# One stream for the second layer's attention, wider gaps between its hand-overs, and a two-wide sum of the gathered rows

## The chip, the cores and the metric

The kernel runs on one NeuronCore of a Trainium2 chip. The metric is the device time of one execution in microseconds (us). PE is the matrix engine, DVE the vector engine, ACT the scalar engine, POOL the engine that issues the gathers, SP the engine that issues the other transfers. All data are float32.

## The reference

The input is x, 4 sequences of 750 frames with 23 features. In short:

```
h = batchnorm(relu(windows_of_5_frames(x) @ W + b))                  # 4 x 746 x 128
h = h + attention0(layernorm(h))   # 8 heads of 16, rotary, causal, some keys hidden, softmax
h = h + memory(layernorm(h))       # per head: top 8 of 128 keys twice, top 8 of the 64 pairs;
                                   # 64 rows a token gathered from two tables of 16384 x 128:
                                   # gelu(row_down . x) * softmax, times row_up, summed
h = h + attention1(layernorm(h))   # depthwise conv, 8 heads; softmax over the top 16 keys only
h = h + experts(layernorm(h))      # router over 8, the best 2; gelu MLP 128 -> 512 -> 128
```

## The kernel before, in words

Each sequence is padded to 750 tokens, which makes 6 tiles of 125 rows and 24 tiles in all. An "item" is one head of one tile, so each attention layer has 192 items, 48 to a sequence and 8 to a tile. Every engine has its own program, written out by hand in one fixed order; they meet at semaphores only. A loop over steps k, the same on each engine, sets what lies beside what.

- **Memory layer.** For each tile g there are 8 rank steps (`rank_piece`, from k = 8g-10) in which DVE finds the 64 rows of every token, and 10 mix steps (`mix_steps`, from k = 8g+4). POOL gathers the 64 rows as four chunks of 16 (L1637 to L1643); a chunk's buffer is free again when PE has summed it. In the mix steps DVE takes dot products (`pk_dots`, L1339), ACT scales each upper row by its weight (`pk_up`, L889), and PE sums the rows with an identity matrix into one bank (`pk_sum`, L552, 16 matmuls of 128 columns a chunk). DVE adds the sum to the tile's rows (`pk_add`, L1374). The first tile's chunk sums fall at mix steps 3, 4, 7, 8.
- **Layer 0 attention** has one tick an item. Ticks 24 to 199 are spread over the 53 steps k = -1 to 51 (3.3 a step). PE computes scores (L409), DVE masks and takes the maximum (L1115), ACT exponentiates (L782), PE turns the weights (L429), ACT copies them (L814), PE multiplies with the values (L444). The next sequence's projections (L477) and their rotation on DVE (L1193) lie among the ticks of the sequence before.
- **Layer 1 attention.** DVE finds the top 16 keys of an item with two MAX8 and two MATCH_REPLACE8 (`top16`, L1130 to L1150). Sequences 0, 1 and 2 run beside the memory layer: each has 54 ticks over 48 steps from k = 55, 103 and 151, so one step in eight holds two ticks, and the last 6 ticks of a sequence hold no new item. Ahead of each sequence its tokens are normalised and turned (`turn(xn_1)`), convolved (`convolve`, L1220 to L1225), projected (`project1`) and only then scored. Sequence 3 runs alone after the memory layer (`top16_alone`, L1156 to L1161), in another 54 ticks with POOL subtracting two exponentials (L1653).
- **Hand-over.** When a tile's last head is done its output passes five engines in turn: ACT copies it (tick +3 after the last item), PE turns it (+3), DVE divides by the softmax sums (`finish_divide`, L1167, +4), PE turns it back (+4), ACT copies (+5), PE multiplies with the output weights (`finish_out`, L469, +5), DVE adds it to the tokens (`finish_add`, L1176, +6). DVE does its two parts ahead of the tick's item.
- **End.** After the last hand-over the last sequence is normalised, turned, routed (`router`, `top2`) and its gates are spread (`gates`, L655), one after the other; PE, ACT and DVE meet (`arrived`, `go_pe`, `go_act`), and then the experts run: 6 groups of 500 tokens, 32 chunks each, two matmuls of 500 columns a chunk (L722, L737), gating on DVE (L1619), gelu on ACT (L1068), a sum on POOL (L1659).

Of the kernel before, what the change touches and what calls it, by code (L numbers as in the profile page):

```python
# [7 lines left out]
ALU = mybir.AluOpType  # L8
# [52 lines left out]
def audio_tower(nc, t):  # L61

    with ExitStack() as ctx:
# [71 lines left out]
        sum_bank = bank[BANK_SUM][0:ROWS, 0:C]  # L135
        O_W = 2 * ROWS

        def s1_banks(n, alone):
            return BANK_Y if alone and n % 2 else 0
# [8 lines left out]
        arrived = sem("arrived")  # L148
        go_pe = sem("go_pe")
        go_act = sem("go_act")  # L150
# [13 lines left out]
        bank_free = {BANK_F: sem("f_free"), BANK_X: sem("x_free"), BANK_Y: sem("y_free")}  # L164
# [48 lines left out]
        usum_free = sem("usum_free")  # L213
# [41 lines left out]
        xTb, conv_t, conv_x = S(768, T_PAD), S(1518, T_PAD), S(2268, T_PAD)  # L255
# [7 lines left out]
        y_bank = [bank[4], bank[6]]  # L263
# [3 lines left out]
        chunks0 = [-(-v // ROWS) for v in visible]  # L267

# [5 lines left out]
        TICKS0 = ITEMS0 + 8  # L274
        TICKS1 = TILES + 6
        K_FIRST, K_END = -10, 8 * (NT - 1) + 14
        SOLO = 10
        C_STEPS = range(-1, 52)
        K_TILE1 = -2
        TICKS_TILE1 = range(18, 24)  # L280

        def ticks0(k):
# [4 lines left out]
            j, n, total = k - C_STEPS.start, len(C_STEPS), TICKS0 - TICKS_TILE1.stop  # L287
            return range(TICKS_TILE1.stop + total * j // n, TICKS_TILE1.stop + total * (j + 1) // n) if j < n else range(0)

        def k_project(b):  # L290
            return 8 * (TPB * b + TPB - 1) + 13

        D_STEPS = 48

        def ticks1(b, k):
            j = k - k_project(b) - 2
            return range(TICKS1 * j // D_STEPS, TICKS1 * (j + 1) // D_STEPS) if 0 <= j < D_STEPS else range(0)

# [3 lines left out]

        def mix_steps(k):
            return [(g, k - 8 * g - 4) for g in range(NT) if 0 <= k - 8 * g - 4 <= 9]

        def project_steps(k):
            return [(b, k - k_project(b)) for b in range(B) if 0 <= k - k_project(b) <= 2]


        def ended(n, after, items):  # L310
            m = n - after
            return [m // H] if 0 <= m < items and m % H == H - 1 else []

        NORMED = {0: (0, 1), 1: (1, 2), 2: (2, 3), 5: (3, 6), 11: (6, 12), 17: (12, 18), 23: (18, 24)}
        PROJECT0 = {TILES * b - 22: b for b in range(1, B)}
        PREP = 4

        def projecting0(n, after):
            return [PROJECT0[n - after]] if n - after in PROJECT0 else []

# [4 lines left out]
        def _(sp):  # L325
# [24 lines left out]
            for s in range(2 * NT - TPB):  # L350
                load_queries(s)
# [4 lines left out]
            for s in range(2 * NT - TPB, 2 * NT):  # L356
                load_queries(s)
# [22 lines left out]
        def _(pe):  # L380
# [14 lines left out]
            def turn(xn, second=BANK_Y):  # L395
                turn_part(xn, 0, BANK_X)
                turn_part(xn, 1, second)


            def scores(layer, s, n, alone=False):  # L400
# [9 lines left out]
                else:  # L410
                    pe.wait_ge(s_free, 1)
                    pe.sem_inc(s_free, -1)  # L412
                    at_bank = s1_banks(n, alone)
# [76 lines left out]
            def project1():  # L490
                pe.wait_ge(conv_ready, 1)
                pe.sem_inc(conv_ready, -1)
                for w in range(2):
                    for f, bk in ((0, BANK_X), (1, BANK_Y)):
                        take(bk)
                        pe.matmul(bank[bk][:, 0:375], a1w[:, w, :], conv_x[:, 375 * f:375 * (f + 1)],
                                  start=True, stop=True).then_inc(qk1_here, 1)
                for f, bk in ((0, BANK_X), (1, BANK_Y)):
                    take(bk)
# [5 lines left out]
                    ins.then_inc(v_here, 1)  # L505

# [38 lines left out]
            def pk_sum(c):  # L545
# [5 lines left out]
                for r in range(RING):  # L551
                    ins = pe.matmul(sum_bank, ident[0:ROWS, 0:ROWS], G[0:ROWS, c, r, C:2 * C],  # L552
                                    start=(c == 0 and r == 0), stop=(c == 3 and r == RING - 1))
                ins.then_inc(usum_ready if c == 3 else ring_free[c], 1)

            def sums_piece(k):
                for g, u in mix_steps(k):
                    if u in (3, 4, 7, 8):
                        pk_sum({3: 0, 4: 1, 7: 2, 8: 3}[u])
# [24 lines left out]
            def tick0(n):  # L584
# [6 lines left out]
                for tile in ended(n, 3, ITEMS0):  # L591
                    if tile:
                        finish_turn(BANK_F)
                for tile in ended(n, 4, ITEMS0):
                    if tile:
                        finish_back(BANK_F)
                for tile in ended(n, 5, ITEMS0):
                    if tile:
                        finish_out(0, BANK_F)
                for f in range(2):  # L600
                    for b in projecting0(n, 2 + f):
                        turn_part(xn_0, f, BANK_F)
                for j in range(8):
                    for b in projecting0(n, 4 + j):
                        project0_part(b, j, BANK_F)
                for b in projecting0(n, 12):
# [10 lines left out]
            def tick1(b, n, alone=False):  # L617
                s0 = NT + TPB * b
                if n + 1 + alone < TILES:
                    scores(1, s0 + (n + 1 + alone) // H, n + 1 + alone, alone)  # L620
                if 1 <= n <= TILES:
                    transposes(1, n - 1, n == 1)
                if 2 <= n <= TILES + 1:
                    values(1, s0 + (n - 2) // H, n - 2, n - 2 == TILES - 1)

            def tick1_end(n, bk):
                for _ in ended(n, 3, TILES):
# [1093 lines left out]
```

## Time and profile before

| what | value |
|---|---|
| median of 3 runs | 3179.3 us (3174.24 to 3180.58) |
| the profiled execution | 3174.37 us, of which the span of the trace is 3172.5 us |
| mean granted PE clock | 0.848 of full speed |
| busy: PE, DVE, ACT, POOL | 74%, 67%, 48%, 57% of the span |

The busy shares are averages over stages that have different limits: the start (to 93 us), layer 0 beside the memory layer (to about 829 us), layer 1 beside it (to about 2485 us), the last sequence alone (to 2790 us), and the experts (from 2831 us). A table of stretches has to be read before any of them is worth something.

### The profile page before, as it was taken

To read this page: it belongs to the slowest core of one execution; us is meant where nothing else is said; L and a number is where in the kernel's file an instruction comes from. 1 tells how busy PE (TensorE), PEld (TensorE's weight loads), DVE (VectorE), ACT (ScalarE), POOL (GpSimd) and SP (SyncE) were. 2 spreads that over 40 slices of the span, in tenths; PEclk is the share of its full clock that TensorE was granted. 3 is DMA by queue.
4 is the path that set the end of the run, shared out by engine and by line. 5 is a ranking of instruction groups with operands and counts; after the bars stand their busy time and mean duration, and the time that the engine had idled before them with its cause. 6 is when DMAs were issued, how large, how long until landed. Compare 5 with 4: busy or idle time off the path is not lost. (4 is left out here: it accounts for less than half of the span.)

```text
span 3172.5 us, 46035 instructions
## 1 busy us (share of the span) xinstructions
PE 2352.6 (74%) x12128; PEld 1615.1 (51%) x12128; DVE 2116.8 (67%) x8119; ACT 1531.4 (48%) x3271; POOL 1815.9 (57%) x1780
## 2 busy tenths in 40 slices
PE   5688788878567767757776676667767777769998
PEld 3455555656455555545554554455555444534443
DVE  3445646454588788859778885887885555647776
ACT  2335454545345434534454454435544445536665
POOL 0244647466666666677667667766664122227776
PEclk7789988989689788867888886788888788879999
DMA  3122323233223333333333333323332100000000
GB/s 64 39 72 67 92 64 99 64 94 91 85 84 95 92 90 91 93 103 94 91 87 100 90 92 101 99 83 94 94 93 66 57 1 2 1 1 4 4 7 7
DMA packets 91892, 217.86 MB, mean 69 GB/s; under 512 B 37665, under 2 KB 40892, under 8 KB 91398
## 3 DMA queue, kind: packets, MB, share of 16 engines
q0 software_dynamic: 73728, 201.42, 22.1%
q1 hardware_dynamic: 17503, 13.49, 1.7%
q8 instruction: 102, 1.67, 0.2%
q14 instruction: 137, 1.11, 0.1%
q10 hardware_dynamic: 422, 0.16, 0.0%
HBM read 210.35 MB, written 1.53 MB: 67 GB/s over the span
## 5 line engine op out<-in xcount | busy, mean ns | idle before, releaser
L1643 POOL DMA_INDIRECT arena<-in_tables,idx x1536 | 1498.4, 976 | 929.5 <-POOLq L1640 468.4
L444 PE MATMUL psum<-att,v_b 125*17 125x125 f32 x3392 | 524.0, 310 | 46.2 <-PEq L440 40.8
L429 PE MATMUL psum<-ident,att 125*125 125x125 f32 x1696 | 313.3, 319 | 315.0 <-PEq L423 312.0
L889 ACT ACTIVATE arena<-arena,vals 125x128 f32<-125x128 f32 x1536 | 464.9, 390 | 34.7 <-ACTq L885 30.0
L429 PEld LDWEIGHTS psum<-ident,att 125*125 125x125 f32 x1696 | 262.9, 220 | 415.5 <-issue 404.9
L444 PEld LDWEIGHTS psum<-att,v_b 125*17 125x17 f32 x3392 | 341.6, 110 | 161.7 <-issue 69.6
L552 PE MATMUL psum<-arena,ident 125*125 125x128 f32 x3072 | 379.5, 284 | 4.1 <-PEq L550 3.9
L552 PEld LDWEIGHTS psum<-arena,ident 125*125 125x125 f32 x3072 | 364.9, 197 | 27.7 <-issue 26.1
L414 PE MATMUL psum<-QK,q_slot 128*125 128x512 f32 x384 | 250.0, 738 | 146.3 <-PEq L412 146.3
L794 ACT ACTIVATE att<-att,negmax 125x746 f32<-125x746 f32 x144 | 131.8, 916 | 465.6 <-ACTq L793 465.3
L1339 DVE CUSTOM_DVE_ANT_0 arena<-arena,xn 125x128 f32<-125x128 f32 x1536 | 340.1, 286 | 7.8 <-DVEq L1077 4.9
L1659 POOL TENSOR_TENSOR att<-att 128x500 f32<-128x500 f32 x192 | 238.7, 1246 | 132.7 <-POOLq L1658 132.1
L1115 DVE CUSTOM_DVE_ANT_0 att<-psum,stage 125x375 f32<-125x375 f32 (+3 forms) x192 | 100.9, 526 | 303.8 <-DVEq L1112 298.6
L1619 DVE TENSOR_TENSOR att<-psum,arena 128x1000 f32<-128x1000 f32 x192 | 230.3, 1200 | 103.8 <-DVEq L1618 103.7
L1068 ACT ACTIVATE att<-att,cols 128x1000 f32<-128x1000 f32 x192 | 215.6, 1129 | 102.2 <-ACTq L1067 102.2
L1653 POOL TENSOR_TENSOR att<-att,stage 125x746 f32<-125x746 f32 x48 | 78.6, 1637 | 285.9 <-POOLq L1651 285.9
L782 ACT ACTIVATE att<-att,negmax 125x375 f32<-125x375 f32 (+3 forms) x192 | 112.8, 588 | 264.1 <-ACTq L781 263.6
L1130 DVE MAX8 m<-att 125x8 f32<-125x746 f32 x144 | 134.6, 935 | 94.2 <-DVEq L1121 94.1
L737 PE MATMUL psum<-att,arena 128*128 128x500 f32 x384 | 192.9, 584 | 5.8 <-PEq L736 5.7
L722 PE MATMUL psum<-xT,arena 128*128 128x500 f32 x384 | 194.0, 588 | 0.8 <-PEq L716 0.8
L409 PE MATMUL psum<-QK,q_slot 128*125 128x375 f32 (+3 forms) x384 | 186.1, 571 | 0.0
L789 ACT COPY att<-psum 125x746 f32<-125x746 f32 x192 | 150.1, 782 | 57.5 <-ACTq L787 56.7
(173 smaller groups left out, 3315.2 us busy)
## 6 DMA issues: line engine op xcount, KB each, us to landing
arena<-in_tables,idx POOLq DMA_INDIRECT x1536
q_slot<-QK SPq DMA_DIRECT2D x384, 7.8 KB
arena<-in_W SPq DMA_DIRECT2D x2, 2048.0 KB, 10.3
arena<-in_x SPq DMA_DIRECT2D x5, 186.5 KB
stage<-in_mask SPq DMA_DIRECT2D x1, 793.5 KB
pkwq<-in_pkwq SPq DMA_DIRECT2D x1, 512.0 KB, 13.9
pkkeys<-in_pkkeys SPq DMA_DIRECT2D x1, 512.0 KB, 14.2
out<-h_tok SPq DMA_DIRECT2D x2, 250.0 KB
```

The source lines that it names most:

```text
L414: pe.matmul(bank[at_bank][0:ROWS, :], lhsT, KT[:, 0:512], start=True, stop=True)
L429: ins = pe.transpose(dst, pr[n % 3][:, ROWS * c:ROWS * (c + 1)], ident[0:ROWS, 0:ROWS])
L444: ins = pe.matmul(bank[BANK_O][row:row + VW, column:column + ROWS], v_b[:, par, h, c, :], pt[n % 2][:, ROWS * c:ROWS * (c + 1)], start=(c ...
L552: ins = pe.matmul(sum_bank, ident[0:ROWS, 0:ROWS], G[0:ROWS, c, r, C:2 * C], start=(c == 0 and r == 0), stop=(c == 3 and r == RING - 1))
L722: pe.matmul(bank[m % FF_RING][:, 0:GROUP], w1[:, m, :], xT[:, g * GROUP:(g + 1) * GROUP], start=True, stop=True).then_inc(z_ready, 1)
L737: pe.matmul(y_bank[g % 2][:, 0:GROUP], w2[:, m, :], g_sum[m % FF_RING], start=(m == 0), stop=(m == FCH - 1)).then_inc(chunk_done, 1)
L889: ins = act.activation(up, up, ACT.Copy, scale=vals[:, k:k + 1])
L1068: act.activation(zg[m % FF_RING], zg[m % FF_RING], ACT.Gelu, bias=col("b1", m)).then_inc(g_ready, 1)
L1339: ins = dve.tensor_tensor_reduce(down, down, xn2[:, g % 3, :], 1.0, 0.0, ALU.mult, ALU.add, xdot[:, k:k + 1])
L1619: dve.tensor_tensor(zg[m % FF_RING], bank[m % FF_RING][:, 0:GROUP].unsqueeze(1).to_broadcast([C, 2, GROUP]), gate[:, :, g * GROUP:(g + 1) ...
L1643: pool.indirect_dma_start(out=G[:, c, r, :], out_offset=None, in_=t["tables"], in_offset=bass.IndirectOffsetOnAxis(ap=idx[p][:, k:k + 1], ...
L1659: pool.tensor_tensor(g_sum[m % FF_RING], zg[m % FF_RING][:, 0, :], zg[m % FF_RING][:, 1, :], ALU.add).then_inc(gs_ready, 1)
```

## The change

- Layer 1 becomes one stream of 192 items, one a step from k = 57 (`A1_AT`); items 0 to 143 run in the step loop (now to k = 201), and item 144, the first of sequence 3, is the next one. No ticks without an item lie between sequences. The projection of the next sequence is cut into single steps (`project_piece`: turn, then queries, keys and values, one step each) and overlaps the last items of the sequence before.
- The hand-overs' steps are moved apart, and DVE does its parts after the step's item: layer 0 (`QUICK`, `EASY`), layer 1 (`EASY1`, `ALONE1`), and also the layer 0 projections (`PARTS`) and the gates (`GATES`).
- The mix steps of the memory layer start one step earlier (`MIX_AT` 3 in place of 4). Layer 0's ticks are spread over 56 steps in place of 53.
- The last tile's hand-over, the last sequence's norm, router and gates run inside the experts' chunks (`LAST`), in bank 7; the meeting of the three engines is gone.
- `pk_sum` sums two rows with one matmul of 256 columns, and `pk_add` adds the two halves. The polynomial before the tanh is two instructions in place of three.

```diff
-        def mix_steps(k):
-            return [(g, k - 8 * g - 4) for g in range(NT) if 0 <= k - 8 * g - 4 <= 9]
+        MIX_AT, MIX_LAST = 3, 9
+        def mix_steps(k):
+            return [(g, k - 8 * g - MIX_AT) for g in range(NT) if 0 <= k - 8 * g - MIX_AT <= MIX_LAST]
+        def project_step(k, p):
+            return [b for b in range(B) if k - p == 8 * (TPB * (b + 1) - 1) + MIX_AT + MIX_LAST]
-        C_STEPS = range(-1, 52)
+        C_STEPS = range(-1, 55)
+        QUICK = dict(copy=3, turn=3, divide=4, back=4, move=5, out=5, add=6, root=7, rooted=8)
+        EASY = dict(copy=3, turn=3, divide=5, back=6, move=8, out=8, add=10, root=12, rooted=13)
+        PROJECT0 = {24: 1, 64: 2, 112: 3}
+        PARTS = (6, 8, 11, 12, 14, 16, 19, 20)
+        A1_AT = 57
+        ITEMS1, D_ITEMS = TILES * B, TILES * (B - 1)
+        K_END = A1_AT + D_ITEMS
+        EASY1 = dict(copy=3, turn=3, divide=4, back=5, move=6, out=6, add=7)
+        ALONE1 = dict(copy=3, turn=3, divide=5, back=5, move=7, out=6, add=8)
+        GATES = {0: (0, 0, 0), 1: (0, 0, 1), 7: (0, 1, 0), 8: (0, 1, 1), 9: (1, 0, 0), 17: (1, 0, 1),
+                 24: (1, 1, 0), 25: (1, 1, 1), 31: (2, 0, 0), 32: (2, 0, 1), 33: (2, 1, 0), 39: (2, 1, 1)}
+        LAST = {"turn": 1, "divide": 6, "back": 5, "move": 9, "out": 8, "add": 13, "root": 15, "norm": 18,
+                "turn0": 17, "copy0": 22, "turn1": 21, "copy1": 26, "logits": 25, "router": 30, "exp": CH + 1,
+                "top": CH + 4, "gates0": CH + 5, "gated0": CH + 10, "gates1": CH + 10, "gated1": CH + 15,
+                "gates2": CH + 15, "gated2": CH + 20, "gates3": CH + 20, "gated3": CH + 25}
...
# PE, pk_sum
-                for r in range(RING):
-                    ins = pe.matmul(sum_bank, ident[0:ROWS, 0:ROWS], G[0:ROWS, c, r, C:2 * C],
-                                    start=(c == 0 and r == 0), stop=(c == 3 and r == RING - 1))
+                w = sum_width(g)     # 2
+                for r in range(0, RING, w):
+                    ins = pe.matmul(sum_bank[:, 0:C * w], ident[0:ROWS, 0:ROWS],
+                                    G[0:ROWS, c, r:r + w, C:2 * C] if w > 1 else G[0:ROWS, c, r, C:2 * C],
+                                    start=(c == 0 and r == 0), stop=(c == 3 and r + w == RING))
...
# DVE, the loop of steps
+            for k in range(K_FIRST, K_END):
+                early, n = ticks0(k), k - A1_AT
+                work, ranks = memory(k), rank_piece(k)
...
+                if n >= 0:
+                    for _ in top16(n):
+                        if next(work, True):
+                            next(ranks, None)
+                for _ in work:
+                    pass
+                for _ in ranks:
+                    pass
+                if n >= 0:
+                    item_end(n, BANK_Y)
...
+            dve.sem_inc(s_free, 1)
+            for n in range(D_ITEMS, ITEMS1):
+                top16_alone(n)
+                item_end(n, BANK_X)
-            settle(dve.drain())
-            dve.wait_ge(arrived, 2)
-            dve.sem_inc(arrived, -2)
-            dve.sem_inc(go_pe, 1)
-            dve.sem_inc(go_act, 1)
```

## Rows read from the trace of the kernel before

**Rows 1.** Stretches of all engines: busy us and instructions of each, clock, DMA, GB/s

```profile
core 0: us, PE busy (x) PEld busy (x) DVE busy (x) ACT busy (x) POOL busy (x), PEclk, DMA share, GB/s
180.00:829.00 649.00, 533.68 (x3069) 375.81 (x3067) 336.88 (x1920) 318.94 (x850) 361.91 (x378) 0.90 0.28 79
829.00:880.00 51.00, 22.18 (x76) 14.37 (x76) 24.83 (x135) 13.99 (x31) 30.50 (x31) 0.56 0.30 85
880.00:2432.00 1552.00, 1080.81 (x6370) 819.32 (x6370) 1233.64 (x5118) 731.70 (x1793) 1067.88 (x1088) 0.82 0.33 94
2432.00:2485.00 53.00, 33.21 (x166) 23.73 (x165) 14.45 (x56) 19.41 (x50) 0.00 (x0) 0.73 0.21 82
2485.00:2790.00 305.00, 220.71 (x1139) 147.18 (x1138) 198.26 (x386) 160.20 (x218) 76.83 (x47) 0.87 0.01 2
2790.00:2831.00 41.00, 18.72 (x89) 14.54 (x87) 6.90 (x40) 8.86 (x15) 1.76 (x1) 0.60 0.00 1
2831.00:3172.00 341.00, 329.31 (x792) 148.60 (x792) 237.43 (x204) 223.30 (x198) 238.74 (x192) 0.99 0.02 5
```

**Rows 2.** Order of time, DVE: start, us, what; the norm that opens a tile's ranking

```profile
1229.39 0.34 DVE L1099 TENSOR_SCALAR xn<-h_tok,mv,rstd 125x128 f32<-125x128 f32 x1
...
1321.30 0.33 DVE L1099 TENSOR_SCALAR xn<-h_tok,mv,rstd 125x128 f32<-125x128 f32 x1
...
1403.49 0.34 DVE L1099 TENSOR_SCALAR xn<-h_tok,mv,rstd 125x128 f32<-125x128 f32 x1
...
1500.08 0.34 DVE L1099 TENSOR_SCALAR xn<-h_tok,mv,rstd 125x128 f32<-125x128 f32 x1
```

**Rows 3.** Order of time, DVE, in a step with two ticks: starts of two items

```profile
1046.43 0.93 DVE L1130 MAX8 m<-att 125x8 f32<-125x746 f32 x1
...
1051.91 0.94 DVE L1130 MAX8 m<-att 125x8 f32<-125x746 f32 x1
```

**Rows 4.** What DVE waited for, 950 to 1340 us: total, times, longest

```profile
DVE o_rec L1167 <- DVEq L1165: 16.2, 5, 8.6
DVE h_tok L1176 <- DVEq L1175: 16.1, 5, 6.4
DVE m L1130 <- DVEq L1121: 11.0, 21, 0.9
```

**Rows 5.** What DVE waited for, 1400 to 1510 us

```profile
DVE m L1130 <- DVEq L1121: 21.0, 3, 20.0
```

**Rows 6.** Order of time, POOL: one gather of 125 rows

```profile
1162.23 0.95 POOL L1643 DMA_INDIRECT arena<-in_tables,idx  x1 [0.30 <-issue]
```

**Rows 7.** What PE waited for, 180 to 829 us

```profile
PE psum L444 <- PEq L440: 33.4, 20, 4.1
PE psum L429 <- PEq L423: 29.7, 24, 3.9
PE psum L477 <- PEq L383: 17.9, 11, 2.4
PE psum L469 <- PEq L383: 14.6, 9, 4.8
```

**Rows 8.** Order of time, PE: one chunk's sum, and two chunks of the experts

```profile
1164.99 3.76 PE L552 MATMUL psum<-arena,ident 125*125 125x128 f32 x32
...
2840.50 1.00 PE L737 MATMUL psum<-att,arena 128*128 128x500 f32 x2
2841.34 1.00 PE L722 MATMUL psum<-xT,arena 128*128 128x500 f32 x2
```

**Rows 9.** What DVE waited for, 2485 to 2790 us

```profile
DVE m L1156 <- DVEq L1121: 40.8, 17, 16.8
DVE h_tok L1176 <- DVEq L1175: 29.6, 5, 7.7
DVE o_rec L1167 <- DVEq L1165: 25.2, 5, 7.8
```

**Rows 10.** Order of time, DVE: starts of two items of the last sequence

```profile
2739.75 0.93 DVE L1156 MAX8 m<-att 125x8 f32<-125x746 f32 x1
...
2744.03 0.93 DVE L1156 MAX8 m<-att 125x8 f32<-125x746 f32 x1
```

More of the change, by code:

```diff
@@ new lines, in audio_tower, with at1 @@
+        EASY1 = dict(copy=3, turn=3, divide=4, back=5, move=6, out=6, add=7)
+        ALONE1 = dict(copy=3, turn=3, divide=5, back=5, move=7, out=6, add=8)
+        def at1(n, stage):
+            return [j for j in range(ITEMS1 // H)
+                    if n == H * j + H - 1 + (EASY1 if j < D_ITEMS // H - 1 else ALONE1)[stage]]
+        PREPARE = dict(stats=8, root=9, norm=10, turn=(11, 11), copy=(12, 12), logits=12, router=13, exp=14, top=15)
+        PREPARE2 = dict(stats=8, root=10, norm=11, turn=(15, 16), copy=(17, 18), logits=23, router=25, exp=27, top=28)
@@ L393, in turn_part, with turn, scores @@
                 ins.then_inc(xT_here, 1)
-            def turn(xn, second=BANK_Y):
+            def turn(xn):
                 turn_part(xn, 0, BANK_X)
-                turn_part(xn, 1, second)
-            def scores(layer, s, n, alone=False):
+                turn_part(xn, 1, BANK_Y)
+            def scores(layer, s, n):
                 h, slot, par = n % H, s % Q_SLOTS, s // TPB % 2
@@ L505, in project1, with project_piece @@
                     ins.then_inc(v_here, 1)
+            def project_piece(k):
+                for b in project_step(k, 0):
+                    turn(xn_1)
+                for w in range(3):
+                    for b in project_step(k, 1 + w):
+                        project1(w)
             def rank_turn(g):
@@ new lines, in gates @@
+            def gates(b, i, f, bk):
+                if (i, f) == (0, 0):
+                    pe.wait_ge(gates_ready, b + 1)
+                take(bk)
+                for j in (range(4), range(4, TPB))[f]:
+                    n = TPB * b + j
+                    ins = pe.matmul(bank[bk][:, ROWS * (j % 4):ROWS * (j % 4 + 1)],
+                                    p_i[:, i, n:n + 1].to_broadcast([ROWS, C]), ident[0:ROWS, 0:ROWS],
+                                    start=True, stop=True)
+                ins.then_inc(gate_here, 1)
@@ L709, in _ @@
-            turn(xn_3, BANK_X)
-            logits(B - 1)
-            pe.wait_ge(gates_ready, B)
-            for i in range(2):
-                gates(B - 1, i, BANK_X)
-            pe.drain().then_inc(arrived, 1)
-            pe.wait_ge(go_pe, 1)
-            pe.sem_inc(go_pe, -1)
+                if n >= -1:
+                    if n == -1:
+                        scores(1, slot1(0), 0)
+                    else:
+                        tick1(n)
+                if not early:
+                    sums_piece(k)
```

554 lines of the change are left out of this document (246 added, 308 removed).

## The prediction

> **What bounds the kernel now.** I read the table of stretches first, since the page's shares mix five stages, then the list of waits of the engine that sets the pace in each stretch, then single rows in order of time for durations.
>
> The table [rows 1] gives seven stretches. From 180 to 829 us (layer 0 beside the memory layer) PE is busy 533.68 of 649 us and its clock is 0.90: PE sets the pace. From 829 to 880 us no attention item runs and PE is busy 22 of 51 us. From 880 to 2432 us (layer 1 beside the memory layer) DVE is busy 1233.64 of 1552 us, and POOL has 1088 gathers, 17 tiles of 64. A gather takes 0.95 us and 0.30 us behind it [rows 6], so a tile needs 64 x 1.25 = 80.2 us of POOL however fast the rest is. From 2432 to 2485 us POOL has stopped and DVE is busy 14 of 53 us: the next sequence waits for its projection. From 2485 to 2790 us the last 48 items run alone, DVE busy 198 of 305. From 2790 to 2831 us everything is busy a little, one after the other. From 2831 us PE is busy 329 of 341 us at clock 0.99.
>
> How near DVE is to POOL's limit shows in the norms that open a tile's ranking, 8 steps apart [rows 2]. From 1229.39 to 1321.30 us, 91.9 us, 9 items are done. From 1321.30 to 1403.49, 82.2 us, only 5: that is POOL's limit, 80.2 plus about 2. I take 82 as the floor. From 1403.49 to 1500.08, 96.6 us for 7 items, a sequence ends and the next is projected; 20.0 us of it is one wait of DVE for the new scores [rows 5].
>
> **Layer 1 beside the memory layer.** The same 144 items now take 144 steps, one each, so 8 to a group of 8 steps. What does such a group cost DVE? Start from 91.9 us for 9 items. One item less is 1051.91 - 1046.43 = 5.5 us less [rows 3]. DVE waited 16.2 us for the turned output and 16.1 us for the projected one over 390 us [rows 4]; 390 / 91.9 = 4.24 groups, so 7.6 us a group. With the spacing of EASY1 each part has most of a step (about 10 us) before it is wanted, against chains that took at most 8.6 us, so I take all of that out, and 1.5 of the 2.6 us that L1130 waited. The second addition per tile adds about 0.45 us, the shorter polynomial gives back about 0.4. That makes 91.9 - 5.5 - 7.6 - 1.5 = 77.3 us. It is less than POOL's 82, so an ordinary group takes 82 and POOL becomes the bound. Two groups in six are longer. One projects: 96.6 - 20.0 = 76.6 us for 7 items, against 91.9 - 2 x 5.5 - 7.6 = 73.3 for 7 ordinary ones after both waits are gone; the excess of 3.3 us is a lower bound since that group had a part of its own waits, and I take 8 us. The other normalises and routes the sequence before, which I put at 7 us. So 85 and 84 us, or a mean near 83. Items, ranks and mix in order on four engines never mesh fully; I add 2 us and take 85 us. Lower end 82, upper end 90, where the hand-overs' waits come back elsewhere.
>
> The ring of gather buffers could be what is late next. A chunk's buffer comes free three mix steps after its dots, and both move by the same one step, so the loop is not longer. Today's group leaves it 91.9 us; at 82 the double-tick step (5.5 us) and a hand-over wait are gone from the same loop, so it shrinks as the pitch does.
>
> From k = 57 there are 17 groups at 85 and a last one (k = 193 to 200) without gathers or ranks: 8 items x 5.5 plus a projection, 55 us. Together 17 x 85 + 55 = 1500 us. Before, 880 to 2485 us is 1605. This holds the 53 us stretch: item 144 follows 143, its projection hidden behind four items. If that cover is too short (items of 5.5 us against a chain of turn, convolution, projection and loads) a wait of up to 15 us is left. Gain 105, with ends -20 (pitch 92, all of the empty ticks' gain lost) and 160 (pitch 82).
>
> **Layer 0 beside the memory layer.** PE's waits [rows 7]: 17.9 us for bank or rotation at L477 and 14.6 for the copied output at L469 belong to the spacings that PARTS and EASY widen, and I take both, with some 5 us of small ones. Of the 63 us at L444 and L429 (waits on ACT and DVE within the item) I take 15, those which follow DVE's own hand-over waits. A clock of 0.90 means a fifth of the stretch at the lower level, 1.2 GHz; rows at that level take about twice as long, and with fewer idle pieces I take 10 us back. Against it, three memory steps more lie here (56 for 53); at 22.5 us of PE a tile of eight steps (four sums of 3.7 us and the ranks' matmuls) that is 8 us. The stretch goes from 649 to 649 - 33 - 5 - 15 - 10 + 8 = 594. With the sums below, 590. Ends: 657 (nothing gained) and 520.
>
> The 51 us from 829 to 880 was three steps with no item and a wait for layer 1's first scores. Those steps now carry layer 0's ticks (counted above), the projection lies in them, and two empty steps (k = 55, 56) of 8 us stay: 16 us. Ends 10 and 35.
>
> **The two-wide sum.** A chunk's 16 matmuls are 32 passes of 128 columns in 3.76 us [rows 8], 3.65 after the tail of the last: 114 ns each. Two passes of 500 columns start 0.84 us apart, 0.84 ns a column, so 128 columns are 107.5 ns and only some 7 ns a pass are not columns. 16 passes of 256 columns make 16 x 222 = 3.55 us. It gives 0.1 us a chunk, 96 chunks, 10 us of PE, and only the 28 chunks in PE's own stage count, 3 to 4 us (taken above). Lower end zero, upper end 10. The additional DVE instruction is in the pitch.
>
> The Trainium skill (TensorE: Matmul & The Clock Gate, "Step-by-step: what each phase is for") says that weight loads are pulled ahead of running matmuls and that a matmul takes as many cycles as it has columns. By that rule the wide form gives less than the row says, and a time 1 to 4 us longer than mine; the trace's 114 against 107.5 ns agrees nearly.
>
> **The last sequence alone.** Undisturbed, items start 4.28 us apart [rows 10], 48 x 4.28 = 205. DVE waited 29.6 and 25.2 us in five hand-overs and 40.8 at L1156, 16.8 of it just at the start [rows 9]. ALONE1 gives each part a tick or two more. What stays is DVE's own work: hand-overs 6 x 1.4 and the norm and router of sequence 2, 9 us: 223. PE has scores, turn and values, about 4.0 us an item, plus gates and hand-overs, some 220 in all, and ACT's gate copies delay it. Two engines near their limit: I add 22 and take 245 us for 305. Ends 228 and 290.
>
> **The end.** Of the 41 us from 2790 to 2831, about 8 stay (last exponential, subtraction, turn, values). The rest moves into the experts' chunks, where PE is the bound: two turns, one back, the output, six turns, six router matmuls, 12 gate matmuls, near 8 us at full clock, and DVE and ACT have slack (237 and 223 of 341 us). ACT has to change its tables for a root and an exponential and back; four chunk buffers hide that but for some 2 us (an estimate). 341 becomes 351, ends 347 and 365. If the cover is gone (a piece waits in PE's order), each wait stops the experts for its length.
>
> **The sum.** 180 (start, unchanged) + 590 + 16 + 1500 + 245 + 8 + 351 = 2890 us of span. The profiled execution is 1.9 us longer than its span: 2892. The median lies 4.9 above the profiled run: 2897, say 2895 us.
>
> **Rivals.** *POOL's floor exactly, and the clock stays up*: pitch 82 in layer 1 (-51), layer 0 at 550 (-40), the last sequence at 230 (-15): about 2790. For it: DVE's 77 us. Against: the norms have never been nearer than 82, and all must be good at once. 0.1.
>
> *DVE keeps the pace of layer 1*: the waits come back at other semaphores (e_ready at L1150, late scores), pitch 90: +85, near 2980. For it: L1130 waited 21 times with no hand-over near, and each engine's order is fixed. 0.17.
>
> *Layer 0 gains nothing*: PE's waits at L444 and L429 grow as those at L477 and L469 go, since ACT is filled with row scaling: +60, near 2955. 0.13.
>
> *POOL slows as DVE fills up*. The interval between gathers is 1.25 us at the median; in layer 1 some stretch to about 1.9. If denser DVE work doubled them, the floor would rise by 2 us a tile: 17 x 2 = +34, near 2930. The Trainium skill (GPSIMD Engine Reference, "Specifications") says that POOL's SBUF interfaces are shared with the vector engine, with contention from instructions with two SBUF inputs, and L1150 is one; the time by that rule is this rival's. 0.05.
>
> *Slower than before*: the ring starves. The mix starts one step earlier, so DVE's dots of the second chunk may meet a gather that has not landed, and DVE then stands still with an item in its order. Now that chunk has about 10 us to spare. The rest of my gain is 175 us, so it decides from a pitch of (1500 + 280 - 55) / 17 = 101 us: each tile would have to wait some 19 us more than at 82; at 105 the time is 3235. Against it: the indices are ready before the buffer is. 0.03. That the stream does not close the gaps (a wait of 20 us stays at each of 3 borders) would cost 60: within the range.
>
> **Chances.** The forecast (2840 to 2940 is its own range) 0.5, the rivals 0.1, 0.17, 0.13, 0.05, 0.03, and 0.02 for no change by several mishaps. The range 2810 to 3010 leaves out some 0.15 to 0.2. Faster by over 0.2% (6 us, what a measurement can tell) 0.95, within it 0.01, slower 0.04.
>
> **What would show it.** Right: no 20 us wait at L1130 or L1156; L1167 and L1176 nearly gone from DVE's waits; norms of tiles 10 to 23 about 82 to 86 us apart; DVE waiting now and then for a gather (L1339); last-sequence items near 5 us; expert matmuls within 10 us of the last values; L552 at 3.6 us with 16 passes. Wrong: a pitch of 90 or more with POOL idle on its ring; PE idle in layer 0 still above 90 us; experts longer than 365 us.

## The result, and the profile after

The change makes the kernel faster: 3040.18 us median (3038.09 to 3040.52, 4 runs) against 3176.77 (3173.75 to 3180.58, 4 runs) on the same chip, a ratio of 0.9568 with a 95% interval of 0.9551 to 0.9585. That is a gain of 137 us. The forecast was a gain of 284 us, to 2895, in a range of 2810 to 3010: the sign was right, the time lies 145 us above the forecast and 30 us above the range.

The table of stretches of the kernel after, cut where its own stages begin and end (to be laid beside [rows 1]):

```profile
core 0: us, PE busy (x) PEld busy (x) DVE busy (x) ACT busy (x) POOL busy (x), PEclk, DMA share, GB/s
180.00:857.00 677.00, 546.98 (x2628) 370.06 (x2628) 323.62 (x1859) 314.44 (x832) 360.61 (x377) 0.87 0.27 75
857.00:918.00 61.00, 37.71 (x159) 27.06 (x157) 39.50 (x243) 24.47 (x65) 42.03 (x43) 0.70 0.33 96
918.00:2436.00 1518.00, 1100.15 (x5289) 790.77 (x5290) 1230.54 (x5086) 745.72 (x1825) 1096.67 (x1076) 0.81 0.33 95
2436.00:2678.00 242.00, 203.11 (x1190) 147.45 (x1190) 199.35 (x389) 163.78 (x221) 76.86 (x47) 0.93 0.05 19
2678.00:2684.00 6.00, 4.04 (x38) 3.40 (x37) 0.49 (x3) 2.37 (x3) 1.75 (x1) 1.00 0.01 3
2684.00:3038.00 354.00, 336.36 (x846) 154.53 (x843) 247.01 (x242) 225.26 (x207) 238.25 (x192) 0.99 0.02 5
```

Layer 0's last item starts at 857.4 us (before: 803.3), and layer 1's first item at 918.5 (before: 879.8). 132 of the 148 us by which the span is longer than forecast are there, 18 more are in layer 1, and the other stages are within 4 us:

| stage | before | forecast | after |
|---|---|---|---|
| 180 us to layer 1's first item | 699.8 | 606 | 738.5 |
| layer 1 until the last sequence's first item | 1605.5 | 1500 | 1517.9 |
| the last sequence alone | 304.5 | 245 | 241.5 |
| from there to the experts | 41 | 8 | 6.5 |
| the experts | 341.3 | 351 | 353.7 |

Layer 1 first. DVE in order of time, the norm that opens a tile's ranking, for the first and the last of 14 groups of 8 steps (that of [rows 2]):

```profile
973.11 0.33 DVE L1124 TENSOR_SCALAR xn<-h_tok,mv,rstd 125x128 f32<-125x128 f32 x1
...
2164.22 0.33 DVE L1124 TENSOR_SCALAR xn<-h_tok,mv,rstd 125x128 f32<-125x128 f32 x1
```

(2164.22 - 973.11) / 14 = 85.08 us; the same 14 groups took 91.44 us each before. What DVE waited for from 920 us, behind the first item's own wait, to 2436 us (total, times, longest):

```profile
DVE arena L1364 <- DMA arena<-in_tables,idx: 78.7, 20, 10.1
DVE m L1155 <- DVEq L1146: 55.9, 73, 4.2
DVE att L1175 <- DVEq L1174: 33.8, 112, 1.0
DVE h_tok L1396 <- DVEq L1393: 23.3, 15, 8.9
DVE s L1262 <- DVEq L1258: 20.9, 15, 3.1
DVE att L1169 <- DVEq L1168: 8.0, 17, 0.8
DVE o_rec L1192 <- DVEq L1190: 3.8, 15, 0.3
```

The first line is new: DVE's dots (L1364) stand before a gather that has not landed, so DVE has overtaken POOL. The waits of [rows 4] for the turned output (now L1192) and the projected one (L1201) are 3.8 us and none, and the 20.0 us of [rows 5] is gone: L1155 never waits more than 4.2.

Now layer 0. What PE waited for from 180 to 857 us, to be laid beside [rows 7]:

```profile
PE psum L512 <- PEq L418: 40.0, 17, 5.6
PE psum L479 <- PEq L475: 40.0, 16, 6.0
PE psum L464 <- PEq L458: 29.4, 28, 4.3
PE psum L521 <- PEq L418: 9.0, 3, 4.2
PE psum L426 <- PEq L418: 4.0, 2, 2.4
```

L512 is the projection's matmul (L477 before), L479 the values' (L444), L464 the transposes of the exponentials (L429); L521 is the projection of the values and L426 the turn of the normalised tile. The wait for the copied output, 14.6 us at L469, is down to 1.3 (L504 now). But the projection's rose from 17.9 to 40.0, the values' from 33.4 to 40.0, and L521 and L426 are new. L512, L521 and L426 wait in `take` (L418), which asks for PSUM bank 3. By the steps in the code each of a hand-over's three turns (from the turn to the divide, from the turning back to the copy, from the output to the addition) now holds that bank over two ticks; before it was one. One such wait can be read in full, in order of time (start, duration, engine, line; in brackets the idle time before):

```profile
564.98 0.30 PE L496 MATMUL psum<-ident,o_tok 125*128 125x125 f32 x1
...
566.99 0.90 PE L444 MATMUL psum<-QK,q_slot 128*125 128x375 f32 x2
567.12 0.29 DVE L1364 CUSTOM_DVE_ANT_0 arena<-arena,xn 125x128 f32<-125x128 f32 x1 [0.28 <-DVEq L1102]
...
570.57 0.54 DVE L1140 CUSTOM_DVE_ANT_0 att<-psum,stage 125x375 f32<-125x375 f32 x1
571.23 0.61 ACT L820 ACTIVATE att<-att,negmax 125x375 f32<-125x375 f32 x1 [4.29 <-ACTq L819]
571.74 0.24 ACT L867 COPY oT<-psum 128x125 f32<-128x125 f32 x1
572.24 0.96 PE L512 MATMUL psum<-xT,a0w 128*128 128x377 f32 x1 [4.36 <-PEq L418]
```

PE turns a hand-over's output back into bank 3 at 564.98 (L496). ACT is to copy it out (L867), but in ACT's order the exponential of an item stands first (L820). That waits for DVE's row maximum (L1140), and DVE does 16 dots of a chunk ahead of it (L1364, 567.12 to 570.57). The projection's part is next in PE's order after the scores of 566.99 and needs the same bank: PE stands still for 4.36 us. Neither the hand-over nor the projection was in a hurry. They only stood in each other's way, because the wider spacing of `EASY` and the spread `PARTS` put both in the same ticks.

The waits are only a part of what layer 0 lost. PE up to the layer's last item, before and after (columns as above):

```profile
180.00:803.30 623.30, 515.96 (x2977) 361.21 (x2975) 324.83 (x1850) 304.37 (x806) 351.83 (x367) 0.91 0.28 80
```

```profile
180.00:857.40 677.40, 547.38 (x2631) 370.41 (x2630) 323.64 (x1860) 314.44 (x832) 361.01 (x377) 0.87 0.27 76
```

Of the 54 us more, 23 are idle time of PE and 31 are busy time, at a granted clock of 0.87 for 0.91.

### The profile page after: what moved, and what is told of

It reads as the page before. It is cut to its first block and busy times, and to the rows that moved or that the text cites. A ratio compares the mean times of both kernels' runs of the same rounds, so it can differ in the third digit from the quotient of the medians.

```text
span 3038.1 us, 42890 instructions
## 1 busy us (share of the span) xinstructions
PE 2339.8 (77%) x10592; PEld 1562.7 (51%) x10592; DVE 2107.5 (69%) x8095; ACT 1530.5 (50%) x3268; POOL 1855.9 (61%) x1780
## 5 line engine op out<-in xcount | busy, mean ns | idle before, releaser
L1642 POOL DMA_INDIRECT arena<-in_tables,idx x1536 | 1538.9, 1002 | 811.1 <-issue 455.9
L479 PE MATMUL psum<-att,v_b 125*17 125x125 f32 x3392 | 526.4, 310 | 49.4 <-PEq L475 47.4
L464 PE MATMUL psum<-ident,att 125*125 125x125 f32 x1696 | 321.7, 326 | 280.3 <-PEq L458 279.4
L938 ACT ACTIVATE arena<-arena,vals 125x128 f32<-125x128 f32 x1536 | 465.7, 391 | 10.8 <-ACTq L934 6.5
L464 PEld LDWEIGHTS psum<-ident,att 125*125 125x125 f32 x1696 | 278.3, 229 | 371.4 <-issue 359.2
L479 PEld LDWEIGHTS psum<-att,v_b 125*17 125x17 f32 x3392 | 343.2, 110 | 166.7 <-issue 75.6
L1364 DVE CUSTOM_DVE_ANT_0 arena<-arena,xn 125x128 f32<-125x128 f32 x1536 | 340.6, 285 | 82.2 <-DMA arena<-in_tables,idx 78.7
L596 PE MATMUL psum<-arena,ident 125*125 125x256 f32 x1536 | 384.8, 407 | 4.4 <-PEq L593 4.4
L1140 DVE CUSTOM_DVE_ANT_0 att<-psum,stage 125x375 f32<-125x375 f32 (+3 forms) x192 | 100.7, 526 | 352.3 <-DVEq L1137 346.5
L596 PEld LDWEIGHTS psum<-arena,ident 125*125 125x125 f32 x1536 | 303.2, 203 | 76.3 <-issue 29.1
L820 ACT ACTIVATE att<-att,negmax 125x375 f32<-125x375 f32 (+3 forms) x192 | 112.9, 589 | 270.3 <-ACTq L819 269.6
L444 PE MATMUL psum<-QK,q_slot 128*125 128x375 f32 (+3 forms) x384 | 188.7, 579 | 0.3 <-issue 0.3
L1155 DVE MAX8 m<-att 125x8 f32<-125x746 f32 x144 | 134.6, 935 | 69.3 <-DVEq L1146 66.7
```

Of the source, the lines that this page charges most:

```text
L464: ins = pe.transpose(dst, pr[n % 3][:, ROWS * c:ROWS * (c + 1)], ident[0:ROWS, 0:ROWS])
L479: ins = pe.matmul(bank[BANK_O][row:row + VW, column:column + ROWS], v_b[:, par, h, c, :], pt[n % 2][:, ROWS * c:ROWS * (c + 1)], start=(c ...
L596: ins = pe.matmul(sum_bank[:, 0:C * w], ident[0:ROWS, 0:ROWS], G[0:ROWS, c, r:r + w, C:2 * C] if w > 1 else G[0:ROWS, c, r, C:2 * C], star ...
L938: ins = act.activation(up, up, ACT.Copy, scale=vals[:, k:k + 1])
L1364: ins = dve.tensor_tensor_reduce(down, down, xn2[:, g % 3, :], 1.0, 0.0, ALU.mult, ALU.add, xdot[:, k:k + 1])
L1642: pool.indirect_dma_start(out=G[:, c, r, :], out_offset=None, in_=t["tables"], in_offset=bass.IndirectOffsetOnAxis(ap=idx[p][:, k:k + 1], ...
```

## The experiments

The kernel before took 3178.25 us beside experiments 1 to 4, 3177.95 beside 6 to 9, 3172.82 beside 5, 10 and 11, and 3175.36 beside 12. Experiments 4, 5 and 12 have one run each. Differences between variants of a few us are smaller than some of their intervals, and are marked so.

**1. Layer 0's old hand-overs and old projections in the changed kernel.**

```diff
-EASY = dict(copy=3, turn=3, divide=5, back=6, move=8, out=8, add=10, root=12, rooted=13)
+EASY = dict(copy=3, turn=3, divide=4, back=4, move=5, out=5, add=6, root=7, rooted=8)
-PROJECT0 = {24: 1, 64: 2, 112: 3}
+PROJECT0 = {25: 1, 73: 2, 121: 3}
-PARTS = (6, 8, 11, 12, 14, 16, 19, 20)
-PROJECT0_VALUES = 22
+PARTS = (5, 6, 7, 8, 9, 10, 11, 12)
+PROJECT0_VALUES = 13
```

> The changed kernel with layer 0's old spacing alone: hand-overs at +3, +3, +4, +4, +5, +5, +6, the next sequence's projections in eight ticks running, from ticks 25, 73, 121. Layer 1, the mix steps and the 56 steps stay as changed. Bank theory (PE in its fixed order waits for bank 3, which the widened hand-overs and the spread projections hold in turn, and the idle time costs clock too): PE's waits at the projection matmuls fall from 40 to under 20 us, layer 0's last item comes some 35 to 55 us sooner than at 857, total near 2995. Rival (three more memory steps and the earlier mix make the stage longer): nothing moves, within 10 us of 3040.

Measured: 2990.97 us (2987.97 to 2998.05), ratio 0.9413 (0.9379 to 0.9448), 49 us faster than the changed kernel. Layer 0's last item starts at 822.8 (857.4), layer 1's first at 873.7 (918.5), and every later stage is as long as in the changed kernel (pitch 84.91, last sequence 241.5, experts 353.7). PE's waits from 180 to 823 us:

```profile
PE psum L479 <- PEq L475: 32.0, 16, 4.4
PE psum L464 <- PEq L458: 22.6, 22, 2.8
PE psum L512 <- PEq L418: 19.6, 11, 3.6
PE psum L504 <- PEq L418: 14.3, 7, 3.9
```

L512 is halved, and the wait for the copied output is back (L504, 14.3 us against 14.6 before at L469), at a far smaller price. So the two edits of layer 0 that I had credited with 33 us cost 49. Up to the last item it is 35 us, and the way from there to layer 1 is 10 us shorter (50.9 for 61.1): the old spacing also ends the layer 8 ticks after its last item, where `EASY` ends it after 13.

**2. Only the hand-overs old** (the `EASY` line above; projections as changed).

> The changed kernel with layer 0's old hand-over spacing, but the new spread projections. Bank theory, if the length of the hand-overs is what holds the bank: near l0_old, 3000. If the spread projections alone cost it: near 3035, with PE's waits at the projections still at 35 us or more.

Measured: 3004.08 us, ratio 0.945 (0.9419 to 0.9482). L512 waits 20.4 us, L426 8.7, L504 7.6. Of the 49 us, 36 come with the hand-overs' spacing alone and 13 more with the projections'. The second is about the size of the intervals. The pair fits the reading that it is their meeting in one bank that costs. The fourth case, the wide hand-overs everywhere beside the old projections, was not run; experiment 9 comes nearest to it.

**3. The changed kernel with one row per matmul.**

```diff
 def sum_width(g):
-    return 2
+    return 1
```

> The changed kernel with one row a matmul in the sum (64 matmuls of 128 columns a tile, one addition). Two-wide as I sized it: PE loses 0.1 us a chunk, DVE gains 0.45 us a tile, POOL bounds layer 1, so within 8 us of 3040. Rival (the wide form lowers the clock or blocks PE longer at a time and is what slowed layer 0): 15 to 40 us faster.

Measured: 3031.4 us (3029.99 to 3037.81), ratio 0.9545 (0.9512 to 0.9578): some 9 us less than with two rows. The two intervals overlap, so this run alone doesn't show it.

**4. DVE lighter in layer 1 of the changed kernel.**

```diff
-dve.match_replace(w_n, top[:, 8:16], w_n, NEG).then_inc(top_self, 1)
...
```

This leaves out the second replacement, with the wait behind it, so that 8 keys of an item are kept and not 16.

> The changed kernel with the second of the two replacements of an item's top keys left out in sequences 0 to 2 (8 keys are kept, not 16), which takes about 1 us from each of DVE's 144 items. If POOL bounds layer 1 beside the memory layer: the norms stay 84 to 85 us apart and the time is within 15 us of 3040. If DVE does: 8 us less a tile, pitch 77, total near 2905.

Measured: 3013.39 us (one run). DVE's busy time from 920 to 2340 us falls from 1173.95 to 1066.07, 6.5 us a tile, and the pitch only from 85.08 to 83.45. The dots' wait for a gather grows instead, from 68.7 to 133.4 us. DVE's longest waits from 920 to 2340 us:

```profile
DVE arena L1361 <- DMA arena<-in_tables,idx: 133.4, 31, 12.0
DVE m L1155 <- DVEq L1146: 85.8, 75, 10.8
```

So POOL sets most of layer 1's pace in the changed kernel. Neither expectation holds to the letter: the time is 27 us below 3040, beyond the 15 of the first, and far from the second's 2905.

**5. The same lightening in the kernel before.**

> The kernel before, with the second match_replace of each item of 16 maxima left out, as in light_after (which leaves it out of the changed kernel), so that keys 9 to 16 may be taken again; DVE has some 8 us a tile less to do in layer 1. In the changed kernel that moved the pitch of layer 1's tiles only from 85.08 to 83.45 us. If in the kernel before DVE's waits at the hand-overs were what set the pitch of 91.44 us, rather than the amount of its work, the pitch falls by less than 3 us and stays above 88. If DVE's own work set it, the pitch falls by the whole amount until GpSimd's gathers bound it, to 83 to 85 us, and the time is some 120 us shorter than 3178.

Measured: 3136.15 us (one run), pitch 89.02 for 91.44. Its DVE waits from 920 to 2340 us:

```profile
DVE m L1130 <- DVEq L1121: 80.5, 74, 20.4
DVE o_rec L1164 <- DVEq L1162: 65.6, 16, 9.0
DVE h_tok L1173 <- DVEq L1172: 62.8, 14, 8.2
DVE att L1147 <- DVEq L1146: 54.7, 93, 3.4
```

In the unaltered kernel before, the two hand-over waits are 44.4 and 40.5 us there; with less work in front of them they grow to 65.6 and 62.8. DVE's busy time fell by 97 us there, 6.3 us a tile, and the pitch by 2.4. So the amount of DVE's work set the smaller part of the old pitch; the waits in its order took up the rest.

**6. Layer 1's hand-overs short beside the memory layer.**

```diff
-EASY1 = dict(copy=3, turn=3, divide=4, back=5, move=6, out=6, add=7)
+EASY1 = dict(copy=3, turn=3, divide=3, back=4, move=5, out=5, add=6)
```

> The changed kernel with layer 1's short hand-over beside the memory layer (division behind the third item, turned back at +4, output at +5, addition behind the sixth item); stream, alone and end as changed. If the longer hand-overs are what took DVE's waits away: the divisions wait some 3 us a tile again, but POOL's limit of 85 us hides most of it, 0 to 25 us slower than 3040. If the even stream alone gave the pitch: within 5 us of 3040. If they are worth the full wait of before: 50 us slower.

Measured: 3034.58 us (3030.42 to 3037.73), ratio 0.9555 (0.9526 to 0.9584), pitch 84.43. DVE's waits from 920 to 2340 us:

```profile
DVE arena L1364 <- DMA arena<-in_tables,idx: 69.8, 20, 6.8
DVE m L1155 <- DVEq L1146: 52.4, 68, 10.8
...
DVE o_rec L1192 <- DVEq L1190: 17.4, 16, 3.9
```

The wait at the divide is back (17.4 us for 3.8) and the pitch is no longer, since DVE has the room. With EASY1 and the even stream the same gain was bought twice: what is left in this run (one item a step, the projection in single steps, the earlier mix) brings the pitch to POOL's, and this much wider spacing adds nothing that can be measured. No run takes these three apart.

**7. The two-wide sum alone, in the kernel before.**

```diff
-for r in range(RING):
-    ins = pe.matmul(sum_bank, ident[0:ROWS, 0:ROWS], G[0:ROWS, c, r, C:2 * C], ...)
+for r in range(0, RING, 2):
+    ins = pe.matmul(bank[BANK_SUM][0:ROWS, 0:2 * C], ident[0:ROWS, 0:ROWS], G[0:ROWS, c, r:r + 2, C:2 * C], ...)
...
-settle(dve.tensor_tensor(h_of(g), h_of(g), sum_bank, ALU.add))
+for i in range(2):
+    settle(dve.tensor_tensor(h_of(g), h_of(g), bank[BANK_SUM][0:ROWS, C * i:C * (i + 1)], ALU.add))
```

> The kernel before with only the two-wide sum (and the second addition on DVE). As sized: PE gains 0.1 us a chunk, DVE, which sets the pace of layer 1, loses 0.45 us a tile: 0 to 8 us slower than before. Rival from sum1 (one-wide was 9 us faster in the changed kernel): 8 to 20 us slower.

Measured: 3194.4 us (3189.02 to 3198.23, 10 runs), ratio 1.0052 (1.0036 to 1.0067): slower, by 16 us. Its stretches, all engines, columns as in [rows 1]:

```profile
180.00:803.00 623.00, 517.01 (x2572) 347.36 (x2571) 320.61 (x1819) 301.26 (x802) 344.81 (x360) 0.89 0.28 78
880.00:2432.00 1552.00, 1087.35 (x5157) 779.09 (x5158) 1219.40 (x5059) 716.67 (x1753) 1055.06 (x1071) 0.79 0.32 92
```

The granted clock is 0.89 and 0.79 where the kernel before has 0.91 and 0.82 in the same stretches; over the whole span it is 0.833 to 0.842 in the ten runs, and 0.842 to 0.853 in those of the kernel before beside them. The sums themselves gain nothing. Their own line (L552) in this kernel and then in the kernel before, from 920 to 2340 us (PE busy, PEld busy, clock):

```profile
920.00:2340.00 1420.00, 245.38 (x992) 193.59 (x992) 0.79 0.32 93
```

```profile
920.00:2340.00 1420.00, 244.96 (x1984) 234.16 (x1984) 0.82 0.33 94
```

With 16 and 32 records a chunk that is 62 chunks in each, at 3.96 us and at 3.95. These are means at two clocks. A single undisturbed chunk, in this kernel, is just shorter than the 3.76 us of [rows 8]:

```profile
1162.54 3.72 PE L552 MATMUL psum<-arena,ident 125*125 125x256 f32 x16
```

**8. Layer 0 with 53 steps** (experiment 1 with `C_STEPS = range(-1, 52)` in place of 55).

> l0_old with layer 0's ticks over 53 steps, as before the change, so the three memory steps k = 52 to 54 stand without ticks. If three steps more in the stage only cost PE's work of some 8 us: layer 0 ends at about 803 to 812 (l0_old: 823), layer 1 starts not sooner than in l0_old (874), total 2990 to 3010. If the shift itself cost the 20 us: layer 1 starts 15 us sooner, total 2975.

Measured: 3004.33 us (2999.03 to 3006.6), ratio 0.9455 (0.9425 to 0.9484), 13 us slower than with 56 steps (the ratios' intervals overlap). Layer 0's last item starts 8 us sooner (814.9), layer 1's first 12 us later (885.6).

**9. Old projections, and short hand-overs only where a projection is near.** The best kernel of this study.

```diff
-... (QUICK if i == 1 else EASY)[stage]]
+... (QUICK if i in (1, 2, 3, 7, 8, 9, 13, 14, 15) else EASY)[stage]]
```

with experiment 1's `PROJECT0`, `PARTS` and `PROJECT0_VALUES`.

> The changed kernel with layer 0's old projections, the short hand-over for the nine tiles that end beside them (and the first), and the wide one for the other fourteen. Bank theory: what the wide hand-over costs is only its meeting with the projections in bank 3, so here its gain at the output matmul (15 us of PE's waits in l0_old) stays and the collisions are gone: 5 to 20 us faster than l0_old's 2991. Rival (a wide hand-over costs by itself, wherever it lies, since layer 0's ticks are short and DVE does it behind the item): slower than 2991, 3000 to 3015.

Measured: 2982.99 us (2978.47 to 2989.91), ratio 0.9397 (0.9368 to 0.9426), 57 us faster than the changed kernel. Layer 1's first item starts at 863.8. PE's waits from 180 to 803 us:

```profile
PE psum L479 <- PEq L475: 40.6, 16, 6.4
PE psum L464 <- PEq L458: 32.5, 33, 3.5
PE psum L512 <- PEq L418: 20.3, 11, 5.1
PE psum L504 <- PEq L418: 6.6, 5, 3.1
```

PE up to the layer's last item:

```profile
180.00:802.50 622.50, 516.61 (x2620) 351.36 (x2620) 320.09 (x1843) 310.12 (x829) 362.39 (x378) 0.91 0.29 82
```

The number of ticks is that of the changed kernel. Its last item starts 55 us later than this one: 24 us are idle time of PE, and 31 us are busy time for nearly the same records (2631 and 2620), at a clock of 0.87 for 0.91. So the width that is harmful beside a projection does no harm away from one, and more than half of the harm comes as a lower clock. That the waits lower the clock is argued from their coming together; no run holds one of the two. Against experiment 1 the 8 us lie within the intervals.

**10. Experiment 9 with one row per matmul, and 11. that with 58 steps** (`C_STEPS = range(-1, 57)`).

> The kernel mixed, with one weighted row per sum matmul (32 per chunk) in place of two side by side. It took 2982.99 us. If the two-wide sum only lowers the granted clock, as the kernel before with the two-wide sum alone showed (16 us slower) and the changed kernel with one row per matmul showed (9 us faster), this one takes 2966 to 2975 us, the clock of the whole span rises from 0.857 by about 0.01, and the pitch of layer 1's tiles stays at 85.0 us, as GpSimd sets it. If the effect of the width was tied to TensorE's waits at the bank of the hand-overs, which are fewer here, the time stays at 2980 to 2986 us.

> The kernel mixed_sum1, with the items of layer 0 spread over 58 steps instead of 56, which also moves layer 1's first item two steps back. The step from 53 to 56 ended layer 0's last item 8 us sooner in the kernel with the old hand-overs, began layer 1 12 us sooner and gained 13 us in all. If DVE and GpSimd still wait on a crowded layer 0 at 56 steps, two more gain another 3 to 9 us. If at 56 the last items are already limited by their own chain, two more steps cost the two that they add: some 10 us each by the steps without an item after it, 10 to 20 us slower than mixed_sum1.

Measured: 2983.46 us (2982.37 to 2994.45), ratio 0.9408 (0.9384 to 0.9431), and 2992.05 us (2989.22 to 2994.0), ratio 0.9425 (0.9409 to 0.9441). The expected 8 to 17 us did not come in experiment 10: the mean clock of the whole span stays at 0.857 and the time is that of experiment 9. So the price of the width holds for the kernel before, and not here. Where POOL sets layer 1's pace PE has slack to lose, which would explain a part. It was argued, not tested, and doesn't explain why layer 0 gains nothing either. Experiment 11 is some 9 us slower: layer 0's last item comes 23 us later (829.2 for 805.8) and layer 1 begins 7 us later. By ratio the two overlap. More spreading shows no gain.

**12. Fewer sums in layer 0.** Experiment 9, in which the first 24 chunks take 2 matmuls in place of 8: it leaves 12 of their 16 rows out of the sum.

```diff
-for r in range(0, RING, w):
+for r in (range(0, RING, w) if g >= 6 else (0, RING - w)):
```

> The kernel mixed, in which the sums of the first six tiles of the memory layer (24 chunks, all before 810 us) take only the first and the last pair of their 16 weighted rows, 2 matmuls in place of 8; this leaves part of the computation out. A chunk of 8 takes 4.26 us of PE in this stretch of mixed, so some 75 to 80 us of PE's work go of the 514 us between 180 and 800, and nothing else changes. If PE's amount of work sets layer 0's pace, the first item of layer 1 comes that much sooner: 863.8 us becomes 785 to 795, and the time 2983 becomes 2905 to 2915. If instead the chain of an item through ACT, DVE and PE and PE's waits in its fixed order set the pace, the waits fill the room: layer 1 begins at 835 to 855 us, PE's idle time between 180 and 800 grows from 106 to above 150 us, and the granted clock falls.

Measured: 2950.08 us (one run), layer 1's first item at 827.3. The sums' own row in experiment 9 and here, in that order (PE busy, PEld busy, clock):

```profile
180.00:864.00 684.00, 110.76 (x416) 88.22 (x416) 0.89 0.29 84
```

```profile
180.00:835.00 655.00, 39.83 (x128) 27.00 (x128) 0.86 0.31 88
```

The first is 26 chunks at 4.26 us. In the second, two chunks are whole (8.5 us) and 24 have 31.3 us, 1.30 each. So 24 x 2.96 = 71 us of PE's work went, and layer 1 begins only 36.5 us sooner. Neither expectation holds (785 to 795, and 835 to 855): the truth is between. The stretch of all engines up to the layer's last item, 769.4 here, to be laid beside that of experiment 9, 802.5:

```profile
180.00:769.40 589.40, 474.36 (x2344) 308.07 (x2344) 320.38 (x1843) 310.15 (x829) 363.63 (x379) 0.87 0.31 87
```

In these stretches the sums' own line falls by 68 us, from 97.5 to 29.4. All other work of PE, which is the same in both, takes 445 us in place of 419 at a clock of 0.87 for 0.91, and PE's idle time grows from 106 to 115 us. So of 68 us taken away 26 came back by the lower clock and 9 as idle time, and 33 were gained. This division rests on one run.

## Why the prediction was wrong, step by step

**The start.** Unchanged, as said.

**Layer 0, 590 us: the step that failed.** I took 33 us off for the waits at L477 and L469, since `PARTS` and `EASY` give each hand-over more room. That reads the two waits as a distance that is too short. For the copied output that was true, and its wait went. The projection's wait was for bank 3, and room does not free a bank: the projection's parts now fall into the longer turns of a wider hand-over, and PE waits for a copy that another engine has far down its order. In place of 33 us less, the spacings cost 49 (experiment 1) to 57 us (experiment 9), and 36 of the 49 come with the hand-overs alone (experiment 2). The further 15 us (waits at L444 and L429) and 10 us (a higher clock) did not come either: the clock went the other way. The granted clock from 180 us to the last item was 0.87 for 0.91 before, while PE stood idle for 130 of 677 us, before for 107 of 623.

The next terms are of the same kind. Even with the bank's waits back near their old size (experiment 9: 20.3 us at L512, 17.9 before at L477), layer 0's last item starts at 802.5, as it did before (803.3). The three memory steps more and all the savings cancel, where I had the stretch shrink by 59 us (649 to 590). Experiment 12 shows the general error: a us less for PE brings half a us here, and most of the other half goes to the lower clock. My rival "layer 0 gains nothing" (+60 us, 0.13) was the right one by name and sign, but of less than half the size, and its mechanism (L444 and L429 grow, as ACT is filled) was the smaller part: L479 and L464, their lines now, grew together by 6 us.

**The empty steps, 16 us: mis-sized.** I counted two steps without an item at 8 us. In fact the last 13 ticks of the 56 steps hold only the last hand-over, so that from the last item of layer 0 (857.4) to the first of layer 1 (918.5) it is 61.1 us, and 61.3 in experiment 9; before it was 76.5. DVE's wait for the first scores of layer 1 fell from 20.4 to 10.8 us, and the empty ticks came for it. By experiment 8 the longer spread is still a net gain, of some 13 us.

**The sum, 3 to 4 us gained: the sign was wrong.** From [rows 8] I worked out 3.55 us a chunk for 3.76. Undisturbed it is 3.72 for 3.76, and in the mean of layer 1 3.96 for 3.95 at a lower clock (experiment 7). My lower end was zero, since I priced the instruction and not the clock: alone, the edit costs 16 us (0.52%, interval 0.36 to 0.67) with a clock 0.02 to 0.03 lower. The Trainium skill (TensorE: Matmul & The Clock Gate, "Step-by-step: what each phase is for"), by which a matmul takes its columns and the weight load is hidden, had pointed nearer to no gain, and the chunk of 3.72 for 3.76 us agrees. Why the clock fell is not settled, and experiments 3 (9 us) and 10 (none) show that the price doesn't carry over.

**Layer 1, pitch 85: right.** 85.08 measured. POOL is the bound for the most part, as experiment 4 shows, and DVE's waits held the pitch at 91 more than its work did (experiment 5). One reason was wrong, though: the room that EASY1 gives is not needed (experiment 6), so that the number is right and one of its terms, the 7.6 us a group for the hand-overs' waits, belongs to other edits. The 17 groups to the item at 2359.8 us take 1441 us (84.8 each, for 85 forecast). The last group of 8 items took 76.6 us where I had 55: that term was mis-sized by 22 us, 8.9 of it one wait for the last weighted sum (L1396, the longest in its line above). The rival "DVE keeps the pace" falls.

**The rival of POOL's slowing.** It does slow, and by about the 2 us a tile that I gave. A gather normally starts 1.25 us after the last, also in the kernel after. Some of POOL's rows in the kernel after; DVE's scalar_tensor_tensor (L1175, two inputs in SBUF, 0.93 us) starts at 1122.4, beside the second, and at 1134.4, beside the third (which has a part of L1315 beside it too):

```profile
1121.31 0.95 POOL L1642 DMA_INDIRECT arena<-in_tables,idx  x1 [0.30 <-issue]
1122.56 1.57 POOL L1642 DMA_INDIRECT arena<-in_tables,idx  x1 [0.30 <-issue]
...
1133.45 2.65 POOL L1642 DMA_INDIRECT arena<-in_tables,idx  x1 [0.30 <-issue]
```

Over the gathers of 920 to 2340 us that have a part of L1175 beside them the mean interval is 1.60 us, from the start of one to the next; before it was 1.36 beside L1150, the same instruction. Summed over a tile, what the intervals have above 1.253 is 4.6 us where POOL waits for nothing (2.5 before), and 0.4 where it waits (8.2 before). So the floor that I set at 82 from one group is 80.2 + 4.6 = 84.8 now, and with the 0.4 it is 85.2, against a pitch of 85.1 over a slightly shorter stretch. That is the mechanism of the Trainium skill's GPSIMD Engine Reference, "Specifications" (shared SBUF interfaces, contention by vector instructions with two SBUF inputs), and the overlap agrees with it; that the second input is the cause no run isolates. I had it as a rival of 2930 us, at 0.05. Its size came true, 2.1 us a tile, and it is inside the 85: the 3 us that I had added to 82 for other reasons covered it. That part of the right pitch is luck.

**The last sequence, 245 us: right**, 241.5. DVE waits 22.4 us for the new scores and for no hand-over:

```profile
DVE m L1181 <- DVEq L1146: 22.4, 26, 4.9
```

**The end, 8 us, and the experts, 351: right**, 6.5 and 353.7.

**The slower rival** (the ring starves): DVE does meet gathers that have not landed, 20 times, 78.7 us in all, 10.1 at the longest. As it has that time to spare, POOL goes on, and the pitch is 85, not 101.

**The range.** With 657 for layer 0 (my own upper end, nothing gained) and 35 for the steps behind it the stage would be 692 of the 738.5 measured. The upper end did not hold a loss, as I had excluded without a reason that more room could make a wait longer.

**What stays open.** What holds layer 0 at 623 us to its last item with PE busy for 517 us of them, beyond that PE's waits and its clock both have a part; why the clock fell in layer 0; and why the two-wide sum is dear in the kernel before and free in experiment 9. Hand-overs of layer 0 in another bank, the direct cure for the collision, were not tried.

## What to carry to other kernels

More distance between the parts of a hand-over cures a wait for data; it does not cure, and can cause, a wait for the buffer that the parts share with other work. Before parts are spread, list for the bank or buffer who takes it in each step, and for each of them which instruction on which engine frees it and what is queued ahead of that. And where an engine is the bound only by its fixed order and its clock, half of a saving may be given back, here more by a lower clock than as idle time: test it by leaving work out before it is priced one for one.

## What the runs showed of the hardware

Two rows side by side in an fp32 sum, half the matmuls for the same columns, left a chunk's time nearly as it was (3.72 us for 3.76 undisturbed, 3.96 for 3.95 in the mean) and, alone in the kernel before, came with a granted clock of 0.833 instead of 0.848 over the span of the profiled runs and with 16 us more. A single gather beside a DVE instruction took up to 2.65 us for 0.95.
